# One layer's selective recurrence on four engines: the last chunk's drive blocks move to GpSimd in one-tensor form, and VectorE's small operations change form or engine

## The edit

GpSimd makes the last chunk's drive block of every state, 64 in a batch where it made 32, with a `tensor_scalar` that takes B as a scalar per partition; ScalarE makes the other three chunks. On VectorE the addition of epsilon and the numbering of the rows go to GpSimd; the normalising reads the reciprocal deviation from PSUM; three products for `xc`, and three for `u`, become one each; the router's bias is added on PE, and `choose` reads the logits in PSUM and has fewer steps. `prepare` begins one unit earlier, and some steps in it and in `finish` move by one to four units.

```diff
         def on_pool(n, c):

-            return n % 2 == 1 and c == TC - 1
+            return c == TC - 1
...
+            def rstd_from_moments(norm, b):
+
+                after(pool, norm.step, b, 2 * TC + 1)
+                pool.tensor_tensor(vare[:], mv[:, :, 1], eps[:], ALU.add).then_inc(norm.step.sem, 1)
+                after(pool, norm.step, b, 2 * TC + 2)
+                pool.tensor_tensor(rstd[:], vare[:], neg_half[:], ALU.pow).then_inc(norm.rstd.sem, 1)
+
+            def number_rows(b):
+
+                after(pool, numbered, b, 0)
+                after(pool, x_saved, b, 0)
+                pool.tensor_tensor(xr[:, :, D:D + 1].bitcast(I32), token_i[:].unsqueeze(2),
+                                   no_number[:].unsqueeze(2).to_broadcast([P, TC, 1]), ALU.add).then_inc(numbered.sem, 1)
+                after(pool, numbered, b, 1)
+                pool.tensor_tensor(token_i[:], token_i[:], per_batch[:], ALU.add).then_inc(numbered.sem, 1)
...
-                after(pool, drive_ps, b, last_unit(n - DRIVES) + 1)
-                pool.tensor_tensor(dT[n % DRIVES][:, c, :], uT[par][:, c, :], bT[par][:, c, n:n + 1].to_broadcast([P, DI]),
-                                   ALU.mult).then_inc(driven_p.sem, 1)
+            def drive(par, n):
+
+                pool.tensor_scalar(dT[n % DRIVES][:, TC - 1, :], uT[par][:, TC - 1, :], bT[par][:, TC - 1, n:n + 1], 1.0,
+                                   ALU.mult, ALU.mult).then_inc(driven_p.sem, 1)
...
+            def normalise_from_psum(norm, b, dst, src):
+
+                after(dve, norm.rstd, b, 1)
+                dve.tensor_copy(psP[:, 0:TC], rstd[:]).then_inc(norm.up.sem, 1)
+                after(dve, norm.up, b, 1)
+                for c in range(TC):
+                    dve.scalar_tensor_tensor(out=dst[:, c, 0:D], in0=src[:, c, :], scalar=mv[:, c, 0:1],
+                                             in1=psP[:, c:c + 1].to_broadcast([P, D]),
+                                             op0=ALU.subtract, op1=ALU.mult).then_inc(norm.xn.sem, 1)
...
-                elif s in (76, 79, 82):
-                    m = (s - 76) // 3
-                    after(dve, dt_ready, b, m + 1)
+                elif s == 82:
+                    after(dve, dt_ready, b, M3)
                     after(dve, uT_mm, b, 0)
-                    dve.tensor_tensor(u[:, m, :], dt[par][:, m, :], xc[:, m, :], ALU.mult).then_inc(u_ready.sem, 1)
-                if s in (53, 56, 59):
-                    m = (s - 53) // 3
-                    after(dve, conv_tanh, b, m + 1)
-                    dve.scalar_tensor_tensor(out=xc[:, m, :], in0=work_a[:, m, :], scalar=1.0, in1=xc[:, m, :],
+                    dve.tensor_tensor(u[:], dt[par][:], xc[:], ALU.mult).then_inc(u_ready.sem, 1)
+                if s == 59:
+                    after(dve, conv_tanh, b, M3)
+                    dve.scalar_tensor_tensor(out=xc[:], in0=work_a[:], scalar=1.0, in1=xc[:],
                                              op0=ALU.add, op1=ALU.mult).then_inc(xc_ready.sem, 1)
...
+                for c in range(TC):
+                    dve.scalar_tensor_tensor(out=rev[:, c, :], in0=psP[:, c * E:(c + 1) * E], scalar=top[:, c:c + 1],
+                                             in1=falling[:], op0=ALU.is_equal, op1=ALU.mult).then_inc(route.sem, 1)
...
+                        mm = pe.matmul(psP[:, c * E:(c + 1) * E], ones_row[:], router_b_sb[0:1, :], start=False, stop=True)
...
-                        prepare(b + 1, 1 - par, s)
+                        prepare(b + 1, 1 - par, s + 1)
```

More of the change, by code:

```diff
@@ L151, in tower @@
         xr = sb("xr", [P, TC, D + 1])
-        token = sb("token", [P, TC])
         token_i = sb("token_i", [P, TC], I32)
+        per_batch = sb("per_batch", [P, TC], I32)
+        eps = sb("eps", [P, TC])
+        ones_row = sb("ones_row", [1, P])
         xc = sb("xc", [P, M3, T])
@@ L174, in tower @@
         gyT = sb("gyT", [P, M3, T])
-        logit = sb("logit", [P, TC, E])
         top = sb("top", [P, TC])
-        tie = sb("tie", [P, TC, E])
         rev = sb("rev", [P, TC, E])
         first = sb("first", [P, TC])
-        chosen = sb("chosen", [P, TC, E])
         chosen_b = sb("chosen_b", [P, TC, E], BF16)
@@ L291, in __init__ @@
                 self.rstd = sig(name + "_rstd", layers)
+                self.up = sig(name + "_up", layers)
                 self.xn = sig(name + "_xn", layers * TC)
@@ L303, in tower @@
         conv_tanh = sig("conv_tanh", M3)
-        xc_ready = sig("xc_ready", M3)
+        xc_ready = sig("xc_ready", 1)
         z_mm = sig("z_mm", TC)
@@ L314, in tower @@
         dt_ready = sig("dt_ready", M3)
-        u_ready = sig("u_ready", M3)
+        u_ready = sig("u_ready", 1)
         uT_mm = sig("uT_mm", M3)
@@ L323, in tower @@
         bT_ready = sig("bT_ready", 1)
-        driven_a = sig("driven_a", TC * NS - NS // 2)
-        driven_p = sig("driven_p", NS // 2)
+        driven_a = sig("driven_a", (TC - 1) * NS)
+        driven_p = sig("driven_p", NS)
         drive_ps = sig("drive_ps", UB)
@@ L398, in tower @@
         FILLS = 3
-        POOL_SETS = 14
-        DVE_SETS = DECAYS + 14
+        POOL_SETS = 15
+        DVE_SETS = DECAYS + 15
         DVE_SETS3 = 6
@@ L468, in drives_at @@
             q, r = divmod(s + 5, 3)
-            return (((2 * q, 0), (2 * q, 1), (2 * q, 2)), ((2 * q, 3), (2 * q + 1, 0), (2 * q + 1, 3)),
+            return (((2 * q, 0), (2 * q, 1), (2 * q, TC - 1)), ((2 * q, 2), (2 * q + 1, 0), (2 * q + 1, TC - 1)),
                     ((2 * q + 1, 1), (2 * q + 1, 2)))[r]
         def on_pool(n, c):
-            return n % 2 == 1 and c == TC - 1
[L476 to L482, removed]
+            return c == TC - 1
         def batches(eng, steps):
@@ L675, in _ @@
             pool.memset(no_number[:], 0).then_inc(pool_set.sem, 1)
-            pool.wait_ge(pool_set.sem, 9)
+            pool.memset(per_batch[:], T).then_inc(pool_set.sem, 1)
+            pool.memset(eps[:], EPS).then_inc(pool_set.sem, 1)
+            pool.wait_ge(pool_set.sem, 11)
             pool.affine_select(out=ident[:], in_=ident[:], compare_op=ALU.not_equal, fill=1.0, base=0,
@@ L683, in _ @@
             pool.tensor_copy(falling[:], falling_i[:]).then_inc(pool_set.sem, 1)
-            pool.tensor_copy(token[:], token_i[:]).then_inc(pool_set.sem, 1)
             pool.wait_ge(loaded.sem, ALL_LOADED)
@@ L742, in steps @@
                     if s < UB or nxt:
+                        mine = [n for n, c in drives_at(s) if on_pool(n, c)]
+                        if NS in mine and nxt:
+                            after(pool, bT_ready, b + 1, 1)
+                            after(pool, uT_ready, b + 1, M3)
                         weigh(*unit_of(b, s))
[L744 to L748, removed]
+                        for n in mine:
+                            if n < NS:
+                                drive(par, n)
+                            elif nxt:
+                                drive(1 - par, n - NS)
+                    if s == 39 and nxt:
+                        rstd_from_moments(n1, b + 1)
                     if s == 40 and nxt:
-                        rstd_of(n1, b + 1, 0)
-                    if s == 41 and nxt:
                         copy_indices(b + 2)
[L753 to L756, removed]
+                    if 42 <= s < 42 + TC and nxt:
+                        gather_embedding(b + 2, s - 42)
+                    if s == 117:
+                        rstd_from_moments(n2, b)
+                    if s == 119:
+                        number_rows(b)
                     if s == UB + START - 1:
@@ L762, in _ @@
                 gather_embedding(0, c)
-            rstd_of(n1, 0, 0)
+            rstd_from_moments(n1, 0)
             copy_indices(1)
@@ L766, in _ @@
                 gather_embedding(1, c)
+            after(pool, bT_ready, 0, 1)
+            after(pool, uT_ready, 0, M3)
             for s in range(-5, 0):
@@ L769, in _ @@
                     if on_pool(n, c):
-                        drive(0, 0, n, c)
+                        drive(0, n)
             for s in range(START):
@@ L862, in prepare @@
                     act.activation(work_a[:, m, :], xc[:, m, :], ACT.Tanh).then_inc(conv_tanh.sem, 1)
-                if s in (58, 61, 90, 93):
-                    c = {58: 0, 61: 1, 90: 2, 93: 3}[s]
+                if s in (58, 61, 92, 95):
+                    c = {58: 0, 61: 1, 92: 2, 95: 3}[s]
                     after(act, z_mm, b, c + 1)
@@ L869, in prepare @@
                     after(act, dtr_mm, b, 1)
-                    after(act, xc_ready, b, M3)
+                    after(act, xc_ready, b, 1)
                     for m in ((0, 1), (2,))[s - 65]:
@@ L892, in prepare @@
                     act.activation(dt[par][:, m, :], psP[:], ACT.Copy).then_inc(dt_ready.sem, 1)
-                elif s in (84, 86, 88):
-                    m = (s - 84) // 2
+                elif s in (86, 88, 90):
+                    m = (s - 86) // 2
```

(98 more changed lines are left out.)

4 lines of the change are left out of this document (removed).

## The computation

```python
h = W_emb.T[x] + W_pos
xz = layernorm(h) @ in_w                       # 384 channels of x_ssm, 384 of z
xc = silu(conv1d(x_ssm, 4 taps) + conv_b)
p = xc @ xproj_w                               # Bm (64 states), Cm (64), one column for dt
dt = softplus(p[..., -1:] + dt_bias); A = -exp(A_log)
def step(s, ins):                              # over 512 positions
    s = exp(A * dt_t) * s + dt_t * B_t * xc_t  # 384 channels x 64 states
    return s, einsum('bn,bdn->bd', C_t, s)
h = h + ((ys + D * xc) * silu(z)) @ out_w
route = softmax(layernorm(h) @ router_w + router_b)   # the first maximum takes the token
```

## Baseline

| what | before |
|---|---|
| measured time, median of 3 runs | 7614.18 us (7605.22 to 7615.9) |
| the profiled execution's own time | 7610.66 us |
| its span in the trace | 7608.9 us |
| busy: PE, DVE, ACT, POOL | 6074.0, 5865.2, 4770.9, 4316.3 us |
| the scan (DVE, L1077), 1536 of them | 3423.1 us, 2270 ns each |
| the weighing (POOL, L719), 1536 | 3633.8 us, 2387 ns each |
| the decays (ACT, L834), 3072 | 2040.7 us, 715 ns each |
| drive blocks on ACT (L844), 3584 | 1968.9 us, 607 ns each |
| drive blocks on POOL (L727), 512 | 431.2 us, 842 ns each |

### Its profile

One profiled execution on the slowest core, in us unless ns is written; L12 is line 12 of the kernel. 1 busy time (PEld: TensorE's weight loads), 2 busy tenths in 40 slices (PEclk: granted clock), 3 DMA queues, 4 the chain that ended last, 5 costly groups with the idle time before them and its releaser, 6 DMA issues.

```text
span 7608.9 us, 112700 instructions
## 1 busy us (share of the span) xinstructions
PE 6074.0 (80%) x36676; PEld 4451.9 (59%) x36677; DVE 5865.2 (77%) x6194; ACT 4770.9 (63%) x8596; POOL 4316.3 (57%) x2424
## 2 busy tenths in 40 slices
PE   6878878778788788788787787498788888888888
PEld 4667677677677676677776776365334334334334
DVE  5998999899999989999998998222566666666666
ACT  5879889889788798798898898132122232232222
POOL 4889889889889888898898899222000000000000
PEclk9989999999899899899899899699788888888888
DMA  1111111111111111111111111311212112112112
GB/s 52 64 62 65 56 67 66 56 66 64 57 67 59 62 65 61 62 65 61 62 65 58 64 66 64 89 36 36 42 32 42 30 33 41 32 29 41 32 36 36
DMA packets 177519, 407.66 MB, mean 54 GB/s; under 512 B 18128, under 2 KB 136528, under 8 KB 144224
## 3 DMA queue, kind: packets, MB, share of 16 engines
q1 hardware_dynamic: 167200, 381.18, 17.2%
q0 software_dynamic: 9792, 20.10, 0.9%
HBM read 350.82 MB, written 50.40 MB: 53 GB/s over the span
## 4 chain that ended last, share of the span: by engine, by line
issue 49%; POOL 33%; PE 9%; ACT 5%; DVE 3%; SPq 1%; DMA 0%; POOLq 0%; DVEq 0%; ACTq 0%
POOL state L719 27%; POOL dT L727 4%; PE psW L1695 2%; ACT dT L844 2%; ACT decay L834 2%; DVE state L1077 1%; PE psY L1705 1%; PE psD L1502 1%; PE psC L1695 1%; POOL x_sorted L736 1%; PE psYT L1510 1%; POOL rows_in L704 1%; POOL rstd L691 0%; PE psB L1718 0%; SPq L571 0%
## 5 line engine op out<-in xcount | busy, mean ns | idle before, releaser
L719 POOL TENSOR_TENSOR state<-state,c_ring 128x1024 f32<-128x1024 f32 x1536 | 3633.8, 2387 | 492.3 <-DVE state L1077 486.7
L1077 DVE TENSOR_TENSOR_SCAN state<-decay,psD 128x1024 f32<-128x1024 f32 x1536 | 3423.1, 2270 | 307.2 <-PE psD L1502 216.2
L834 ACT ACTIVATE decay<-dt,a_neg 128x511 f32<-128x511 f32 x3072 | 2040.7, 715 | 616.2 <-DVE state L1077 614.7
L1502 PE MATMUL psD<-ident,dT 128*128 128x128 f32 x12288 | 1762.4, 290 | 733.9 <-DVE state L1077 717.3
L1502 PEld LDWEIGHTS psD<-ident,dT 128*128 128x128 f32 x12288 | 1478.6, 150 | 1008.5 <-DVE state L1077 769.9
L844 ACT ACTIVATE dT<-uT,bT 128x384 f32<-128x384 f32 x3584 | 1968.9, 607 | 0.0
L1510 PE MATMUL psYT<-ident,state 128*128 128x128 f32 x12288 | 1691.6, 284 | 126.6 <-POOL state L719 126.4
L1510 PEld LDWEIGHTS psYT<-ident,state 128*128 128x128 f32 x12288 | 1475.3, 148 | 164.8 <-POOL state L719 163.7
L691 POOL TENSOR_TENSOR rstd<-vare,neg_half 128x4 f32<-128x4 f32 x65 | 66.6, 1025 | 2222.8 <-DVE vare L1063 2222.8
L1006 ACT ACTIVATE pT<-psW 128x512 f32<-128x512 f32 x768 | 413.3, 598 | 304.0 <-PE psW L1796 303.5
L1020 ACT ACTIVATE th<-psW 128x512 f32<-128x512 f32 x144 | 86.0, 597 | 761.2 <-PE psW L1874 503.3
(11 more groups left out here) (266 smaller groups left out, 6098.0 us busy)
## 6 DMA issues: line engine op xcount, KB each, us to landing
c_ring<-c_dram SPq DMA_DIRECT2D x256, 1024.0 KB, 4.7
parts_dram<-parts SPq DMA_DIRECT2D x34, 576.0 KB, 3.7
qs<-parts_dram SPq DMA_DIRECT2D x102, 192.0 KB, 6.2
ks<-parts_dram SPq DMA_DIRECT2D x102, 192.0 KB, 12.1
xt_in<-x_sorted SPq DMA_DIRECT2D x72, 96.5 KB, 1.9
h_in<-h_dram SPq DMA_DIRECT2D x17, 384.0 KB, 3.4
y_in<-y_tok SPq DMA_DIRECT2D x17, 384.0 KB, 4.1
w_sb<-w SPq DMA_DIRECT2D x4, 1536.0 KB, 19.7
```

The costliest lines, as they stand in the source:

```text
L719: pool.tensor_tensor(state[v % STATES][:], state[v % STATES][:], by, ALU.mult).then_inc(weighed.sem, 1)
L834: last = act.activation(decay[v % DECAYS][:, j, 1:T], dt[par][:, m, 1:T], ACT.Exp, scale=a_neg[:, m, n:n + 1])
L1077: dve.tensor_tensor_scan(flat(state[v % STATES]), flat(decay[v % DECAYS]), flat(psD[v % 2]), 0.0, ALU.mult, ALU.add).then_inc(scanned.sem, 1)
L1502: mm = pe.transpose(psD[v % 2][:, j, c * P:(c + 1) * P], dT[n % DRIVES][:, c, m * P:(m + 1) * P], ident[:])
```

## Forecast, written ahead of the run

The recurrence bounds the kernel: sixteen rounds of about 293 us, POOL and DVE delaying each other. POOL's 260 to 265 us plus 15 idle make about 280 us a round, saving about 215 us: 7400 us, range 7265 to 7570.

## On the chip

Run time went down by 1.8%.

| what | before | after |
|---|---|---|
| measured time, median of four runs each | 7613.1 us (7605.22 to 7615.9) | 7471.72 us (7468.55 to 7484.4) |
| ratio after/before | | 0.9819, 95% interval 0.9802 to 0.9836 |
| one round (mean of 15, from one batch's gating `gy` to the next) | 293.7 us | 284.3 us |
| POOL busy, and idle, in one of these rounds | 260.5, 33.2 us | 275.1, 9.2 us |
| DVE busy, ACT busy in the same round | 268.2, 252.1 us | 247.9, 238.6 us |

A round is the time from the first gating to the last, divided by 15: (4796.9 - 390.8) / 15 before, (4654.0 - 389.2) / 15 after. 141 us are saved between the first gating and the last.

What follows compares the result with a forecast made beforehand.

Steps and rivals of the forecast that it cites:

- GpSimd and VectorE hold each other up: In the recurrence: POOL idles 30 us a round for DVE's scans, while DVE's small operations wait for POOL's long instructions.
- ScalarE is off the path: In the recurrence: ACT, busy 251 us a round, gives up 32 blocks of 384 columns and does not set the time.
- GpSimd becomes the limit: In each recurrence round after the change: POOL sets the time, not quite full, with a round of about 280 us.
- GpSimd's work of 260 to 265 us a round: POOL's busy time per recurrence round, 259 us before: 64 blocks at 28 to 32 us replace 32 at 27 us.
- The one-tensor block was put at 0.43 to 0.5 us: Each drive block on POOL in its new form, estimated from two memsets, against 0.842 us before.
- 15 us of idle time for GpSimd: POOL's idle time in each recurrence round after the change, where it had 34 us.
- a round of 280 us: One of sixteen recurrence rounds, 13 to 14 us less than about 293; sixteen save about 215 us.
- VectorE down to 240 us: DVE's busy time per recurrence round falls from 266 to about 240 us through less small work.
- Three products of 512 columns made one: On DVE in each recurrence round: merging three products cuts 7.6 us to about 3.
- 64 cheaper blocks stand against 32 dear ones: POOL's drive blocks per round: 64 one-tensor blocks cost 28 to 32 us, against 27 us for 32 two-tensor ones.
- The strongest way to the other side: If one-tensor blocks cost as much as two-tensor: POOL works 286 us, round 301, time about 7745 us; slower had chance 0.12.
- The chances, 0.85 for faster and 0.03 for the same: Odds given for the whole kernel's measured time: 0.85 faster, 0.03 the same, 0.12 slower.

## Looking back

### Why the prediction was right, and where it was wrong

The main cause of the measured gain is the change to VectorE's small work (the additions, the cast, the normalising, the products and the routing): its waits behind GpSimd became shorter, so the scans came sooner and GpSimd ran dry less. With this work alone changed (and the earlier start of the preparation and the moved steps that go with it), and GpSimd's drive blocks as they were, the kernel went from 7617.57 (the kernel before on the same chip) to 7372.18 us. With the drive blocks alone changed, GpSimd making the last chunk of all 64 states in the one-tensor form, it went to 7694.76, slower than before. Both together give 7471.72. So the small work is worth 223 to 245 us, and the change of the blocks costs 77 to 100 of them.

- **That GpSimd and VectorE hold each other up, and that VectorE's small operations wait rather than work: right.** An addition on 128x4 values took 4453 ns inside the recurrence and 170 ns behind it, in the same kernel. GpSimd's waits for the scan fell from 486.7 to 223.9 us when this work alone changed, and to 138.2 with the blocks as well.
- **That ScalarE is off the path: borne out.** The fastest kernel of the study, 7315.09 us, where GpSimd makes 32 one-tensor blocks a round, leaves ScalarE with 251 us of work a round, as before; the blocks changed alone took 15.6 us a round off it and lost 77 us. No kernel relieved ScalarE without loading GpSimd, so what the relief alone is worth was not tried; it is less than the blocks cost.
- **That GpSimd becomes the limit: right.** It is busy 275.1 of 284.3 us in a round. When the old two-tensor form of its blocks made it 12 us busier, with nothing else changed, the round grew by 15.
- **GpSimd's work of 260 to 265 us a round: wrong, this term of the sum was mis-sized.** The one-tensor block was put at 0.43 to 0.5 us, from two memsets, which read no tensor; it takes 586 ns in the median and 627 in the mean, since some of the blocks wait for VectorE. 64 of them cost 40 us, not 28 to 32, and GpSimd has 275 us of work.
- **15 us of idle time for GpSimd: too much.** It was 9.2. The two errors are of opposite sign: a round of 280 us was forecast and 284.3 came out, a saving of 141 us where 215 was predicted. That they offset each other was luck: 275 us of work with the 15 us of idle time would have made a round of 290 us, by the prediction's own sum about 7560 us.
- **VectorE down to 240 us: too low; it is at 248.** Three products of 512 columns made one were to fall from 7.6 to about 3 us, as if each of the three waited; the one instruction of 1536 columns takes 7.66. In the kernel before the first of the three took 5.4 us and the others 1.1 each, so there was one long wait before and there is one now. And the addition that was handed to GpSimd came back as idle time of VectorE, which the sum did not have: it waits 9.3 us a round for GpSimd's answer, where it waited 3.5.
- **What the sum left out: that the moved blocks have a price of their own.** It let 64 cheaper blocks stand against 32 dear ones as nearly even. Taken apart, the cheaper form of the 32 blocks that GpSimd already made is worth 57 us (7372.18 to 7315.09), and the 32 further blocks cost 157 us (7315.09 to 7471.72).
- **The strongest way to the other side, that a one-tensor block costs as much as a two-tensor one: the mechanism is real.** With GpSimd's 64 blocks in the two-tensor form the kernel took 7725.26 us, near the 7745 that had been named, and slower than before. The form of this one instruction decides the sign of the change.
- **The chances, 0.85 for faster and 0.03 for the same.** The gain is clear of the noise (ratio 0.9819, interval 0.9802 to 0.9836), but at 1.8% it is small: whoever calls a change of under 2% the same has the outcome that was given 0.03.

The Trainium skill, "GPSIMD Engine Reference", section "Engine selection", calls GpSimd about twice slower than VectorE for operations of two inputs and roughly at line rate for one. The traces agree in the direction: the one-input block takes 586 ns against 826 in the median, a ratio of 1.4 between the two forms on GpSimd. No run has VectorE make a block, so neither figure against VectorE is shown.

What was not tried is a kernel with the merged `xc` and `u` products, the routing or the moved steps undone alone, so their share of the 223 to 245 us is open. By the groups on VectorE, `u` fell from 4.9 to 2.5 us a round, `xc` not at all, and the changed steps of the routing took 5.6 us a round before and 5.2 after. Two pieces were undone, each alone in the whole change: with the numbering of the rows back on VectorE the kernel took 7511.69 us, 40 more, and with the old normalising 7574.09 us, 102 more.

### What to carry to other kernels

When a tiny VectorE operation takes microseconds, compare it with the same line in a stretch where GpSimd rests; if it is short there, it is waiting. Then look at the single durations and not at their mean: here one operand in PSUM took the normalising product from 1343 to 410 ns, while three products made one kept their 7.6 us, as only the first of the three had a long wait. Handing such an operation to GpSimd brings less than its duration where VectorE soon waits for GpSimd's answer anyway: the additions and that wait, 12.4 us a round together, became a wait of 9.3, and with the cast and its addition back on VectorE, at 7.5 us a round, the wait was 4.3 us shorter. Work moved from an engine with slack to the one that will be the limit has a price, which is seen only when the two halves of such a change are priced apart: here 32 more blocks gave GpSimd 21.5 us more work a round and made the round 10.7 us longer, and 12 us more work for the same 64 blocks made it 15 us longer.

### What the runs showed of the hardware that was not expected

A VectorE instruction that waits for GpSimd does not get its turn as soon as GpSimd's instruction in hand ends. Four kernels with the same product for `xc` differ in the drive blocks alone. In each of the 15 rounds GpSimd finished, after the one in hand, one more instruction with 32 one-tensor blocks a round (the product took 5.87 us), two with 32 two-tensor blocks (6.73), three, at times four, with 64 one-tensor blocks (7.66), and four with 64 two-tensor blocks (9.83); ahead of the recurrence it took 1.76 us.

How busy GpSimd is in the round as a whole does not settle such a wait. `rounded` (128x1536, one input) took 0.93 us in all three kernels with 32 blocks a round, and 2.45 us with the whole change (GpSimd busy 275 of 284 us) and 6.60 with its 64 blocks in the two-tensor form (287 of 299); but it took 4.32 us with the one-tensor blocks alone changed, where GpSimd was busy only 271 of 300 us. What decides when GpSimd lets VectorE in was not tried.
